# Layers three and four of a graph network: recurrences taken column by column in row order instead of scans, and a sixth fetched column in layer four

## What was changed

Both layers take the row-order form. Layer three's VectorE takes 18 maxima a group, of a column of the slot before it and the gathered column, straight from the ring into the row slot. Layer four uses layer one's functions with one head. The picks and hots stand between these steps; fetches run three groups ahead and hots four, with three groups filled before the loop. All stores are SyncE's. Row slots are five in both layers, the decay, copy and scan buffers are gone. Layer four fetches six columns by TensorE and gathers twelve, and its 25 scatters stand before the first gather.

```diff
-C = [5, 6, 7, 5]
+C = [5, 6, 7, 6]
...
-ROW_SLOT = [0, 1, 2, 0, 1]
+ROW_SLOT = [[0, 1, 2, 0, 1], [0, 1, 2, 0, 1], [0, 1, 2, 3, 4], [0, 1, 2, 3, 4]]
...
-SLOT_BEFORE = [(-1, 3), (-1, 4), (-1, 2), (0, 0), (0, 1)]
+SLOT_BEFORE = [[(-1, 3), (-1, 4), (-1, 2), (0, 0), (0, 1)]] * 2 + [[(-1, s) for s in range(5)]] * 2
...
-                if l in SOFT:
-                    gather_group(l, 16, 0)
-                    if l == 0:
-                        fetch_dst_rows()
-                        gather_group(l, 16, 1)
-                    scatter_er(1 if l == 0 else 2)
-                    for s in range(2 if l == 0 else 1, U):
-                        gather_group(l, 16, s)
-                with nc.gpsimd.Fori(1 if l in SOFT else 0, IT) as it:
+                if l == 0:
+                    gather_group(0, 16, 0)
+                    fetch_dst_rows()
+                    gather_group(0, 16, 1)
+                    scatter_er(1)
+                    for s in range(2, U):
+                        gather_group(0, 16, s)
+                elif l == 3:
+                    scatter_er(2)
+                with nc.gpsimd.Fori(0 if l else 1, IT) as it:
                     for s in range(U):
                         gather_group(l, it * 16 + 16, s)
...
-            def decays(l, g, s):
...
-            def store_rows(l, g, it, s):
...
+            def weigh_rows(l, it, s):
 
                 g = it * U + s
+                heads = UNITS[l]
+                rows = row_slot(l, s)
+                act.wait_ge(logits_ready[l], g + 1)
+                nc.scalar.activation(wexp[:, s, :, 0:heads, :], wexp_in[:, s, :, 0:heads, :],
+                                     ACT.Exp).then_inc(w_ready[l], 1)
+                before, of = SLOT_BEFORE[l][s]
+                wait_slot(l, it, s)
+                act.wait_ge(row_read[l], g + (READ0 + 2 + U * before + of - s))
+                act.wait_ge(w_ready[l], g + 1)
+                by_head = rows.rearrange("p j (h c) -> p h j c", h=heads)
+                nc.scalar.copy(by_head[:, :, :, D:D + 1],
+                               wexp[:, s, 0, 0:heads, :].rearrange("p h (j a) -> p h j a", a=1))
+                nc.scalar.copy(by_head[:, :, :, D + 1:D + 2],
+                               mxv[:, 0:heads, bass.ds(g * G + 1, G)].rearrange("p h (j a) -> p h j a", a=1))
+                for h in range(heads):
                     for j in range(G):
+                        ins = nc.scalar.activation(rows[:, j, h * 66:h * 66 + D], ring[:, s, j, :], ACT.Copy,
                                                    scale=wexp[:, s, 0, h, j:j + 1])
+                    if l == 0 and h == 0 and (not isinstance(g, int) or g + 1 < NG):
                         copy_turned(g + 1)
+                ins.then_inc(mult_ready[l], 1)
...
-            def fill_and_hot(l, it, s):
...
-            def scans(l, g, s):
...
+            def fetch_steps(l, it, s):
                 g = it * U + s
+                it4, s4 = later(it, s, 4)
+                s3 = (s + 3) % U
                 fills_three = not isinstance(g, int) or g + 3 < NG
                 hot_four = not isinstance(g, int) or g + 4 < NG
+                picked = None
                 if hot_four:
+                    wait_hot(l, it4, s4)
                 if fills_three:
+                    wait_fill(l, g + 3, 0)
+                def at(j):
+                    nonlocal picked
+                    if j < 2 * NT and j % 2 and hot_four:
+                        ins = hot_tile(l, s4, j // 2)
+                        if j // 2 == NT - 1:
+                            ins.then_inc(hot_ready[l], 1)
+                    q, b = (0, j // 2) if j < 2 * NB else (1, j - 2 * NB)
+                    if fills_three and b < NB and (q or j % 2 == 0):
+                        if b == 0 and q:
+                            wait_fill(l, g + 3, 1)
+                        elif b:
+                            step.need(picked)
+                            v.nop(nofuse=True)
+                        ins = pick(l, s3, q, b)
+                        if b < NB - 1:
+                            picked = step.mark(ins)
+                        else:
+                            ins.then_inc(filled[l], 1)
+                return at
+            def sum_weighed(l, it, s):
+                g = it * U + s
+                heads = UNITS[l]
+                rows, back = row_slot(l, s), row_slot(l, (s - 1) % U)
+                fetch_at = fetch_steps(l, it, s)
+                dve.wait_ge(mult_ready[l], g + 1)
+                v.sem_inc(slot_free[l], 1)
+                summed = [None] * heads
                 for j in range(G):
+                    for h in range(heads):
                         c0, c1 = h * 66, h * 66 + 65
                         if j == 0:
+                            dve.wait_ge(scanned[l], heads * g + 1)
                         else:
                             step.need(summed[h])
                         ins = v.scalar_tensor_tensor(rows[:, j, c0:c1], back[:, G - 1, c0:c1] if j == 0 else rows[:, j - 1, c0:c1],
                         if j < G - 1:
                             summed[h] = step.mark(ins)
                         else:
+                            ins.then_inc(scanned[l], 1)
                     if j == 1:
+                        v.sem_inc(row_read[l], 1)
+                    fetch_at(j)
+            def max_rows(it, s):
+                g = it * U + s
+                rows, back = row_slot(2, s), row_slot(2, (s - 1) % U)
+                dve.wait_ge(row_stored[2][s], it * 16 + 16)
+                dve.wait_ge(filled[2], fills(g, 1))
+                dve.wait_ge(gathered[s], it * (16 * GP[2]) + rows_in(2))
+                fetch_at = fetch_steps(2, it, s)
+                raised = None
+                for j in range(G):
+                    if j == 0:
+                        dve.wait_ge(scanned[2], g + 1)
+                    else:
+                        step.need(raised)
+                    ins = v.scalar_tensor_tensor(rows[:, j, :], back[:, G - 1, :] if j == 0 else rows[:, j - 1, :],
+                                                 neg[:, bass.ds(g * G + j, 1)], ring[:, s, j, :], ALU.add, ALU.max)
+                    if j < G - 1:
+                        raised = step.mark(ins)
+                    else:
+                        ins.then_inc(scanned[2], 1)
+                    fetch_at(j)
+                v.sem_inc(slot_free[2], 1)
+            def first_fills(l, n):
+                for i in range(3):
+                    make_hot(l, i)
+                fill(l, 0, 0, 0)
+                fill(l, 0, 0, 1)
+                make_hot(l, 3)
+                for i in range(1, n):
+                    fill(l, i, i, 0)
+                    fill(l, i, i, 1)
...
-            def loop_soft(l):
...
+            def loop_last():
                 def group(it, s):
+                    it1, s1 = later(it, s, 1)
+                    g1 = it * U + s + 1
+                    if not isinstance(g1, int) or g1 < NG:
+                        logits(3, g1, it1, s1)
+                    sum_weighed(3, it, s)
+                first_fills(3, 3)
                 expand_er(2, 1)
+                logits(3, 0, 0, 0)
+                run_groups(group, (G - 1) + 2 * (NB - 1) + 6)
...
-            def loop_max(l):
...
+            def loop_max():
+
+                first_fills(2, 3)
+                run_groups(max_rows, (G - 1) + 2 * (NB - 1))
```

More of the change, by code:

```diff
@@ L115, in gnn @@
         run_tab = [dram(f"run_tab{l}", [EP + 1, ROWW[l]]) for l in range(4)]
[L118 to L121, removed]
+        ring_big = sb("ring_big", [P, U * G * D + 2 * G * D])
+        ring = ring_big[:, 0:U * G * D].rearrange("p (s j f) -> p s j f", s=U, j=G)
+        prod = ring_big[:, U * G * D:].rearrange("p (h j f) -> p h j f", h=2, j=G)
         corr = ring_big[0:NP, 0:NK * 132]
@@ L146, in hot @@
             i = s % U % HR
-            if l == 0:
[L148 to L154, removed]
+            space, o = wz[:, :, :].rearrange("p a c -> p (a c)"), i * n
+            if l and i == 2:
+                space, o = before_loops if l == 1 else spare_big[:, :, :].rearrange("p a c -> p (a c)"), 0
+            return space[0:NP, o:o + n].bitcast(BF16).rearrange("p (a e) -> p a e", a=NT)
         ends = rows_big[0:NP, 0:NK * 256]
@@ L315, in gnn @@
         w_ready = {l: sem(f"w_ready{l}") for l in (0, 3)}
-        dec_ready = {l: sem(f"dec_ready{l}") for l in (2, 3)}
         scanned = [sem(f"scanned{l}") for l in range(4)]
[L318 to L322, removed]
+        mult_ready = {l: sem(f"mult_ready{l}") for l in (0, 1, 3)}
+        row_stored = [[sem(f"row_stored{l}_{s}") for s in range(U)] for l in range(4)]
+        row_read = {l: sem(f"row_read{l}") for l in SOFT}
         bond_added, turned, turn_copied, dots_ready = (sem(n) for n in (
@@ L339, in gnn, with row_slot @@
         assert NG == U * IT and J == G * NG
[L341 to L371, removed]
+        def row_slot(l, s):
```

(161 more changed lines are left out.)

179 lines of the change are left out of this document (28 added, 151 removed).

## The computation

```python
# layer three: largest weighed neighbour
w = norm[src] * norm[dst]
s = segment_max(f[src] * w, dst)
# layer four: attention with one head
h = x @ W
e = leaky_relu((h @ att_src)[src] + (h @ att_dst)[dst], 0.2)
m = segment_max(e, dst)
ex = exp(e - m[dst])
alpha = ex / (segment_sum(ex, dst)[dst] + 1e-16)
out = segment_sum(alpha[:, None] * h[src], dst) + bias
# every layer
x = layernorm(x + layer(x))
```

## Baseline

| | before |
|---|---|
| time of the profiled execution | 3474.09 us |
| its span | 3472.1 us |
| TensorE busy | 2587.8 us, 75% |
| VectorE busy | 2464.6 us, 71% |
| GpSimd busy | 2494.1 us, 72% |
| ScalarE busy | 1591.0 us, 46% |
| chain that ended last, by engine | GpSimd 50%, issue 24%, VectorE 12%, TensorE 8% |
| granted TensorE clock, 1880 to 2520 us (layer three) | 1.00 |
| granted TensorE clock, 2660 to 3390 us (layer four) | 0.87 |

### Its profile

One profiled execution on the slowest core, in us unless ns is written; L12 is line 12 of the kernel. 1 busy time (PEld: TensorE's weight loads), 2 busy tenths in 40 slices (PEclk: granted clock), 3 DMA queues, 4 the chain that ended last, 5 costly groups with the idle time before them and its releaser, 6 DMA issues.

```text
span 3472.1 us, 63491 instructions
## 1 busy us (share of the span) xinstructions
PE 2587.8 (75%) x17351; PEld 1849.7 (53%) x17351; DVE 2464.6 (71%) x6731; ACT 1591.0 (46%) x4930; POOL 2494.1 (72%) x2391
## 2 busy tenths in 40 slices
PE   2499888888548777888857999999923767777763
PEld 1377666666436555555555766666622444444443
DVE  6489777778668788888855555555544888888885
ACT  1267565656417778888831434333310222222222
POOL 6777777777437777777636877777766777777773
PEclk9899898988669998999958999999956998988885
DMA  7144444444214555555432222222211222222221
GB/s 217 33 140 148 138 139 139 139 139 130 93 35 158 188 176 173 174 196 181 173 140 60 79 79 73 79 78 73 75 38 40 78 72 73 78 73 73 79 67 34
DMA packets 171889, 377.57 MB, mean 109 GB/s; under 512 B 79799, under 2 KB 102615, under 8 KB 159998
## 3 DMA queue, kind: packets, MB, share of 16 engines
q1 hardware_dynamic: 73262, 232.22, 18.3%
q0 software_dynamic: 85424, 89.25, 12.8%
q10 hardware_dynamic: 12960, 53.92, 4.0%
HBM read 155.43 MB, written 219.59 MB: 108 GB/s over the span
## 4 chain that ended last, share of the span: by engine, by line
POOL 50%; issue 24%; DVE 12%; PE 8%; DMA 3%; DVEq 1%; ACT 1%; POOLq 0%; SPq 0%; ACTq 0%
POOL ring_big L586 46%; PE ps L901 7%; DVE rows_big L1465 3%; POOL rows_big L626 3%; DVE ring_big L1202 2%; DMA rows_big<-dst_rows,bound_i 1%; DVE wz L1180 1%; POOL er_edges L597 1%; DVE rows_big L1443 1%; DMA idx<-in_src 1%; DVEq L82 1%; DMA run_tab<-rows_big 1%; DVE ring_big L1201 0%; DMA rows_big<-run_tab,end_i 0%; DVE rows_big L1349 0%
## 5 line engine op out<-in xcount | busy, mean ns | idle before, releaser
L586 POOL DMA_INDIRECT ring_big<-x_tab,idx x1620 | 1656.6, 1023 | 581.3 <-issue 491.6
L901 PE MATMUL ps<-gauss,rows_big 125*128 125x320 bf16 x8100 | 1178.2, 309 | 331.5 <-DVE rows_big L1180 285.9
L901 PEld LDWEIGHTS ps<-gauss,rows_big 125*128 125x128 bf16 x8100 | 809.3, 101 | 700.1 <-DVE ring_big L1202 281.3
L586 POOL DMA_INDIRECT ring_big<-in_x,idx x585 | 611.6, 1046 | 181.0 <-issue 177.7
L901 PE MATMUL ps<-dec_run,wz 125*128 125x320 bf16 x3375 | 521.1, 321 | 117.5 <-DVE wz L1180 113.0
L901 PE MATMUL ps<-er_mx,wz 125*128 125x320 bf16 x3240 | 479.4, 313 | 150.6 <-DVE wz L1180 146.5
L1202 DVE COPY_PREDICATED ring_big<-mask,ps 128x192 f32<-128x192 uint8 (+2 forms) x1440 | 515.0, 358 | 53.0 <-issue 9.6
L741 ACT ACTIVATE rows_big<-ring_big,gauss 128x64 f32<-128x64 f32 x1944 | 467.7, 333 | 151.3 <-DVE ring_big L1202 109.2
L901 PEld LDWEIGHTS ps<-dec_run,wz 125*128 125x128 bf16 x3375 | 351.5, 105 | 277.5 <-issue 86.2
L901 PEld LDWEIGHTS ps<-er_mx,wz 125*128 125x128 bf16 x3240 | 327.3, 102 | 302.5 <-DVE ring_big L1202 131.7
L683 ACT COPY rows_big<-dec_run 128x1152 f32<-128x1152 f32 (+1 forms) x90 | 222.4, 2471 | 511.6 <-DVE dec_run L1320 511.6
(11 more groups left out here) (279 smaller groups left out, 2277.9 us busy)
## 6 DMA issues: line engine op xcount, KB each, us to landing
run_tab<-rows_big SPq DMA_DIRECT2D x36, 2304.0 KB, 8.3
run_tab<-rows_big SPq DMA_DIRECT2D x36, 1188.0 KB
run_tab<-rows_big ACTq DMA_DIRECT2D x45, 594.0 KB, 3.1
rows_big<-in_edge_attr SPq DMA_DIRECT2D x45, 576.0 KB
ring_big<-x_tab,idx POOLq DMA_INDIRECT x1620
run_tab<-rows_big ACTq DMA_DIRECT2D x45, 576.0 KB, 2.9
run_tab<-dec_run SPq DMA_DIRECT2D x9, 2304.0 KB
xw<-quot_tab SPq DMA_DIRECT2D x90, 156.2 KB
```

What stands on the lines that cost most here:

```text
L586: nc.gpsimd.indirect_dma_start(ring_of(l)[:, s, j, 0:D], None, x_tab[l], bass.IndirectOffsetOnAxis(ap=idx[:, s, j:j + 1], axis=0)).then_in ...
L901: last = nc.tensor.matmul(ps[:, BANK0[l][q] + c - c0, 0:NB * D], hot(l, s)[:, a, c * P:(c + 1) * P], split(l)[:, t, a * NB:(a + 1) * NB, : ...
```

## Expected

The prediction took GpSimd to bound layers three and four before the change, with TensorE nearly as tight in layer three. From 3474.6 us it took 28 saved in layer four and added 15 lost in layer three: about 3462 us, range 3425 to 3502.

## Measured

Run time stayed within half a per cent, up by 0.18%.

The changed kernel takes 3480.98 us (median of 20 runs, 3474.71 to 3488.53) against 3474.95 us before (20 runs, 3467.24 to 3482.18): a ratio of 1.0018 with an interval of 1.0012 to 1.0024. It is a shade slower, by some 0.2%.

The account below looks back on a forecast made before the run.

Parts of the forecast that it names:

- 28 us saved in layer four: Layer four: twelve gathers take 15.0 us a group, 56 us less over 45 groups; VectorE's 15.4 us leaves 28 us saved.
- 15 us lost in layer three: Layer three: a period of 15.7 us, no better than before, and three groups filled before the loop; 15 us lost.
- no better than before: Layer three: with waits the new order's period is 15.7 us a group, the same as GpSimd's 15.7 us before.
- Three groups filled before the loop: Layer three: three groups must be filled before the loop starts; counted with the unchanged period as 15 us lost.
- The ring that was named for layer three: Layer three: TensorE's first part (8.2 us) and VectorE's first ten steps (7.2 us) wait on each other; 15.7 us with waits.
- VectorE at 15.4 us a group: Layer four: additions, picks, hots and logits come to about 15.0 us a group on VectorE, 15.4 with gaps.
- its slower case: Layer three's ring takes 16.5 us a group, layer four's VectorE 16.2 us; about 3515 us; chance of slower 0.30.
- The gathers, thought to be delayed by the scan: Layer three: without the scan, gathers fall from 1.124 us towards layer four's price of 0.946 us, about 14 us a group.

## Review

### Why the prediction was wrong

It forecast 3462 us, faster, with 3425 to 3502 as the range. The range held the time; the direction did not: the ratio of 1.0018 lies within 0.2%, to which it gave a chance of 0.13. Its sum was 28 us saved in layer four and 15 us lost in layer three; measured were 32.6 saved, 32.1 lost, and 7.0 more lost in layers one and two. The main cause is in layer three: VectorE waits there in every group for index rows that SyncE can load only when the group before is done, and with that one load moved ahead the kernel took 3444.35 us, a ratio of 0.9931.

- **Layer three, 15 us to be lost: the step that failed.** The prediction said that a group takes 15.7 us after the change, "no better than before", so that the pace costs nothing, and that filling three groups before the loop costs 15 us. What failed is the pace. From the first scan or first maximum on, over the first 41 groups, VectorE took 15.18 us a group before and 15.72 after: 22 us lost, where the prediction put nothing. VectorE's scans and maxima, before and then after:

```profile
1878.63 2.68 DVE L1320 TENSOR_TENSOR_SCAN dec_run<-dec_run,wz 128x1216 f32<-128x1216 f32 x1
...
2501.08 2.69 DVE L1320 TENSOR_TENSOR_SCAN dec_run<-dec_run,wz 128x1216 f32<-128x1216 f32 x1 [5.76 <-ACT wz L793]
...
2548.65 2.69 DVE L1320 TENSOR_TENSOR_SCAN dec_run<-dec_run,wz 128x1216 f32<-128x1216 f32 x1 [10.14 <-ACT wz L793]
```

```profile
1921.33 0.28 DVE L1228 SCALAR_TENSOR_TENSOR rows_big<-rows_big,neg,ring_big 128x64 f32<-128x64 f32 x1 [6.11 <-PE ps L789]
...
2565.98 0.29 DVE L1228 SCALAR_TENSOR_TENSOR rows_big<-rows_big,neg,ring_big 128x64 f32<-128x64 f32 x1 [5.61 <-PE ps L789]
...
2574.01 18.53 DVE L1228 SCALAR_TENSOR_TENSOR rows_big<-rows_big,neg,ring_big 128x64 f32<-128x64 f32 x57
```

  Before the change GpSimd did take some 15.6 us a group, as the prediction said, but its first gather began 37 us before the first scan, and VectorE, at 15.18 us, worked off that lead through the layer. After it VectorE waits for something else in every group.
- **Three groups filled before the loop.** This term was nearly right. The first maximum comes 81.6 us after the store of layer two's features, where the first scan came 45.9 us after it: 36 us later. Some 24 of them come back at the end, where the last three groups have no picks (VectorE's copies of fetched rows out of TensorE's products) and their maxima run through in 18.5 us from 2574.01 us on. The rest, 12 us, stands against the 15 forecast; 22 and 12, less 2 us behind the last group, are the 32.1 us. This was read from the trace and not tried alone.
- **The ring that was named for layer three.** The prediction said that VectorE and TensorE take turns, 7.2 us of VectorE's first ten steps and 8.2 us of products, 15.7 us with waits. That ring exists, but it was over-sized: the first ten steps (maxima with picks and hots between them) were added up as if they ran one behind the other, and the trace shows them overlapping, 5.5 us from the start of a group to the last hot's end (a maximum lasts 0.28 us and the next instruction starts 0.20 us after the maximum began). Once the wait for the index rows is gone, this ring sets the pace: 14.7 us in the group read, 14.89 on average.
- **What stood there in its place.** That the period came out at 15.7 us as forecast was luck: another ring set it. The load of the index rows, from which VectorE makes the one-hot matrices (hots) for TensorE's fetch, stands in SyncE's program behind the next load of gather indices and the row store, and both of these wait for the end of the group. VectorE needs the rows at the start of the next group: 9 us of its own group, 1 us until SyncE has issued the load, 4.3 to 6.2 us until it has landed. Between 1930 and 2560 us VectorE stood 240.2 us in 38 waits for that transfer. With only that load moved ahead, in layer three alone, layer three took 769.9 us in place of 804.6, 34.6 us less, and 2.6 less than before the change. So the late issue is worth the whole loss of the layer. The prediction looked at what each engine computes and never at when SyncE could issue the loads that the new lead of four groups asks for.
- **Layer four, 28 us to be saved.** The size was nearly right, the mechanism in part. The profiles show 858.7 us before and 826.1 after, 32.6 less. GpSimd with thirteen gathers a group set the pace before, as the prediction said: with five fetched columns again and all else of the change kept, the kernel took 3524.91 us, a ratio of 1.0152 to the kernel before against 1.0018 for the change, so the sixth column alone is worth some 46 us. With twelve gathers it foresaw VectorE at 15.4 us a group, a little above GpSimd, and VectorE does set the pace, at some 15.3 us. But it got there by adding up VectorE's steps one behind the other, and left out a wait of some 1.6 us a group at the head of the additions (60.9 us in 39 groups): with the index rows loaded early in both layers 16.8 us of that were left, VectorE waited for GpSimd's gathers instead, and the kernel took 3439.27 us. The 28 us also do not follow from its own terms: 16.3 less 15.4 us over 45 groups are about 39. Nor does the 3515 us of its slower case: 36 us on 3474.6 are 3511.
- **Not the store itself.** With layer three's stores issued by ScalarE again and the load left late, the kernel took 3480.68 us, a ratio of 1.0028 against 1.0018 for the change: the place behind the store in the queue is not what costs, the wait for the end of the group is.
- **The gathers, thought to be delayed by the scan.** Right: they fell from 1124 to 957 ns in layer three. A group of the kernel before shows how (start us, us, engine, line, operation, and in brackets the idle time before it with its releaser):

```profile
...
2440.35 0.94 POOL L586 DMA_INDIRECT ring_big<-x_tab,idx  x1 [0.30 <-issue]
...
2440.67 2.69 DVE L1320 TENSOR_TENSOR_SCAN dec_run<-dec_run,wz 128x1216 f32<-128x1216 f32 x1 [6.43 <-ACT wz L793]
...
2441.60 2.52 POOL L586 DMA_INDIRECT ring_big<-x_tab,idx  x1 [0.30 <-issue]
...
2444.42 0.95 POOL L586 DMA_INDIRECT ring_big<-x_tab,idx  x1 [0.30 <-issue]
...
```

A gather that meets the scan takes 2.52 us instead of 0.94. The Trainium skill says in "SBUF — State Buffer", section "Who interferes with whom", that a VectorE instruction with two SBUF inputs contends with a GpSimd instruction that reads SBUF. The trace agrees for the scan of layer three, whose inputs both lie in SBUF, if a gather is such an instruction, which no run here shows by itself. In layer four of the kernel before the scan took its second input from PSUM, lasted as long (2.73 us), and the gathers took 0.946 us. The new maxima of layer three have two SBUF inputs as well, but last 0.28 us each, and the gathers beside them stay at 0.957 us.

- **Layers one and two.** The prediction gave them nothing. In the profiles they end 7.0 us later, of which 4.5 us lie in layer two; the four other kernels with the new buffers end them 4 to 11 us later than the one profile of before. In layer two the 2.3 MB row stores land in 9.1 us (median) instead of 8.3, and ScalarE waits 63.4 us for them instead of 40.5. Why they land later stays open.

### What to carry to other kernels

When work is moved further ahead, follow its loads back to the engine that issues them: SyncE issued them here in the order of its program, and a load behind a "wait for the end of this group" came too late for the start of the next one: VectorE stood 240.2 us in 38 waits for it. Put the loads that lead the most, and wait for the least, first. When a slow engine is relieved and the time stays, look in the trace at what ends the wait of the engine that now stands still; here one row, VectorE idle until xw<-quot_tab (the index rows), named the cause. And for "no better than before", take the pace of the engine that the new order will bind, and not only that of the old bottleneck: GpSimd took some 15.6 us a group before, VectorE 15.18.

### What the runs showed of the hardware that was not expected

- The same transfer of index rows (218.8 KB to 125 partitions) took from 4.3 to 6.2 us from issue to landing in three consecutive groups of layer three, and giving the row store to another queue did not shorten it (5.0 to 5.7 us in the four groups read).
- VectorE stood still twice in every fifth group of layer four, 7 times each between 2745 and 3340 us, 20.7 us in all before the logits' product and 18.6 us before their sum, with nothing in the profile that it waited for ("issue"). The kernel before shows one such wait in every fifth group too (21.5 us in 7 waits), and its loads of index rows were 15.0 to 15.7 us apart in layer four, and 20.1 to 20.7 us in every fifth group. In layer three of the changed kernel VectorE has no such pause above 0.2 us. What causes it stays open.
